# Two graph layers over 200,000 edges: the row of link sums by a TensorE product with ones

**Trace summary.** How to read it: one execution, slowest core, us unless ns; L and a number is a source line. 1 busy time by engine, 2 the same in 40 slices (tenths; PEclk the granted TensorE clock), 3 DMA queues, 4 the chain that set the end, 5 groups by cost and what they waited for, 6 DMA issues and landing times. The chain is left out here.

```text
span 7256.5 us, 117463 instructions
## 1 busy us (share of the span) xinstructions
PE 5913.8 (81%) x25898; PEld 4630.8 (64%) x25898; DVE 4980.2 (69%) x12562; ACT 3061.7 (42%) x10078; POOL 3676.6 (51%) x4022
## 2 busy tenths in 40 slices
PE   8967777777777777777999976888888888888888
PEld 5545556555555565556999965666666666666666
DVE  4557788778877887776777745666666566666667
ACT  3344444444444444442333323444444444444440
POOL 1155555545555555452444455555555556555533
PEclk9979889889988988888999986666666666666669
DMA  5667777777777777773222235666666656666659
GB/s 182 199 205 223 225 226 231 221 219 226 230 222 224 223 228 221 217 227 102 85 85 84 84 101 146 164 164 169 167 169 164 166 161 171 169 168 165 166 142 295
DMA packets 722950, 1312.98 MB, mean 181 GB/s; under 512 B 109087, under 2 KB 502131, under 8 KB 722420
## 3 DMA queue, kind: packets, MB, share of 16 engines
q0 software_dynamic: 200192, 634.41, 32.8%
q1 hardware_dynamic: 416578, 396.48, 18.8%
q10 hardware_dynamic: 105650, 276.43, 10.3%
HBM read 964.16 MB, written 342.73 MB: 180 GB/s over the span
## 5 line engine op out<-in xcount | busy, mean ns | idle before, releaser
L817 PE MATMUL bank<-ev,oh 128*128 128x264 f32 x7040 | 2565.6, 500 | 63.9 <-DVE ev L1289 49.4
L515 POOL DMA_INDIRECT Gf<-kv_tab,srcs x1564 | 1503.7, 961 | 1420.9 <-DVE ev L1289 913.9
L515 POOL DMA_INDIRECT Gf<-ft_tab,srcs x1564 | 1593.6, 1019 | 1125.1 <-DVE ev L1289 685.5
L817 PEld LDWEIGHTS bank<-ev,oh 128*128 128x128 f32 x7040 | 1631.7, 246 | 364.4 <-DVE ev L1289 76.5
L1289 DVE TENSOR_TENSOR ev<-Gf,ex 128x528 f32<-128x528 f32 x1760 | 1229.7, 699 | 2.1 <-ACT ex L679 1.3
L817 PE MATMUL bank<-qs,oht 128*128 128x256 f32 x3520 | 1035.2, 421 | 201.1 <-issue 115.0
L817 PE MATMUL bank<-Gf 128*128 128x128 f32 (+3 forms) x6284 | 1195.0, 343 | 4.5 <-ACT Gf L572 3.3
L611 ACT ACTIVATE absd<-lane,dlocs 128x128 f32<-128x128 f32 x3520 | 1112.4, 388 | 3.8 <-DVE bms L1164 3.8
L817 PEld LDWEIGHTS bank<-Gf 128*128 128x128 f32 x6284 | 936.7, 192 | 170.6 <-issue 98.2
L817 PEld LDWEIGHTS bank<-qs,oht 128*128 128x128 f32 x3520 | 662.6, 209 | 401.4 <-issue 324.7
L1304 DVE SCALAR_TENSOR_TENSOR acc<-acc,same,bank 128x264 f32<-128x264 f32 x1540 | 735.0, 477 | 112.1 <-PE bank L817 72.8
(11 more groups left out here) (158 smaller groups left out, 6307.4 us busy)
## 6 DMA issues: line engine op xcount, KB each, us to landing
sums<-acc ACTq DMA_DIRECT2D x440, 528.0 KB
qs<-q_tab SPq DMA_DIRECT2D x880, 128.0 KB
qs<-dst_tab SPq DMA_DIRECT2D x880, 128.0 KB
Gf<-sums SPq DMA_DIRECT2D x196, 132.0 KB, 2.3
kv_tab<-Gf SPq DMA_DIRECT2D x98, 260.0 KB, 2.1
Gf<-in_x SPq DMA_DIRECT2D x196, 128.0 KB, 2.2
Gf<-kv_tab,srcs POOLq DMA_INDIRECT x1564
Gf<-ft_tab,srcs POOLq DMA_INDIRECT x1564
```

The lines of the kernel that those rows point to most:

```text
L515: pool.indirect_dma_start(out=rows[layer][:, m % SLOTS[layer], k, :], out_offset=None, in_=tab, in_offset=bass.IndirectOffsetOnAxis(ap=src ...
L817: return nc.tensor.matmul(o, a, r, start=first, stop=end)
```

**Starting point.**

- median of 3 runs: 7268.32 us (7267.3 to 7272.77)
- the profiled execution's own time, and its span: 7258.39 us, 7256.5 us
- busy PE (matmul) / PEld (weight load): 5913.8 us (81%) / 4630.8 us (64%)
- busy DVE (VectorE): 4980.2 us (69%)
- busy ACT (ScalarE): 3061.7 us (42%)
- busy POOL (GpSimd): 3676.6 us (51%)
- mean granted TensorE clock, share of full speed: 0.808
- 1000 to 3200 us (layer 0): PE, DVE, ACT busy; clock: 1687.77, 1745.97, 1048.56 of 2200 us; 0.90
- 4100 to 5500 us (layer 1): PE, DVE, ACT busy; clock: 1131.91, 827.20, 575.41 of 1400 us; 0.67

**Computes.**

```python
# layer 0
score = jnp.einsum('ehd,ehd->eh', K[src], Q[dst]) / np.sqrt(HD) + edge_bias
m = jax.ops.segment_max(score, dst, num_segments=n)
ex = jnp.exp(score - m[dst])
denom = jax.ops.segment_sum(ex, dst, num_segments=n)
out = jax.ops.segment_sum((ex / denom[dst])[:, :, None] * V[src], dst, num_segments=n)
# layer 1
e = jax.nn.leaky_relu(el[src] + er[dst], 0.2)
m = jax.ops.segment_max(e, dst, num_segments=N)
e = jnp.exp(e - m[dst])
s = jax.ops.segment_sum(e, dst, num_segments=N)
out = jax.ops.segment_sum(feat[src] * (e / s[dst])[:, :, None], dst, num_segments=N)
```

**Change tried.** ScalarE's activation that copies the transposed links out of PSUM no longer sums each partition into `wa`, and the tile `wa` is gone. TensorE makes the first of the three rows by a product of a column of ones with `arep`, the untransposed links, where it had transposed `wa`; the other two rows are made as before. It stands behind the same wait.

```diff
@@ sbuf tiles
-        wa = sb("wa", [P, 1])
@@ scalar
             def links(B):

                 act.wait_ge(E_["pat"], B.c + 1)
-                act.activation(ats[:, 0:P], bank[7][:, 0:P], ACT.Copy,
-                               accum_out=wa[:, 0:1]).then_inc(E_["ats_made"], 1)
+                copy(ats[:, 0:P], bank[7][:, 0:P], E_["ats_made"])
@@ tensor
             def row_values(B):

                 pe.wait_ge(E_["scan_a"], 2 * B.c + 2)
-                for q, v in enumerate((wa[:, 0:1], scan1[:, P - 1:P], scan2[:, 0:1])):
+                mm(bank[7][0:1, 0:P], ones[:, 0:1], arep[:, :])
+                for q, v in ((1, scan1[:, P - 1:P]), (2, scan2[:, 0:1])):
                     m = tr(bank[7][0:1, q * P:(q + 1) * P], v)
                 m.then_inc(E_["rows_mm"], 1)
```

**Predicted.** No engine was taken to bound a block alone, but a chain passing between engines, with pauses at most seams. Layer 0's 7 plus layer 1's 12 less ScalarE's 10 gave plus 9 us: 7277 us, range 7238 to 7308 us.

**Outcome.** New time over old: 1.0039, so close to no change.

The changed kernel takes 7296.41 us in the median (7262.84 to 7308.61), beside 7266.48 us of the kernel before on the same chip (7253.65 to 7273.26). The ratio is 1.0039, with a 95% interval of 1.0027 to 1.0050: 28 us slower, 20 to 36.

A forecast was written before the change was run, and what follows sets the result against it.

The forecast's parts named there:

- the sum: Whole kernel: 7 us for layer 0 plus 12 for layer 1 less 10 for ScalarE, plus 9 us or 0.12%.
- its price: TensorE's group of the row: the product adds one pass of 128 columns, 0.11 us per block at full clock.
- its shares: Portions on the path: 0.6 of the pass in layer 0, nearly all in layer 1, a quarter at most for ScalarE.
- ScalarE loses a READ_ACCUMULATOR of 0.19 us per block: ScalarE ahead of ats: 220 x 0.19, 42 us, come off an idle engine; a quarter at most counts, minus 10 us.
- The opposite case: ScalarE's seam work gates TensorE's next spread: all 42 us count, the extra pass hides, about 7228 us; no own chance given.
- TensorE's added work is one further pass of 128 columns: Between scans and row copy: an f32 product takes two passes, a transposition one; 0.38 less 0.27, 0.11 us per block.
- The clock is the full one in both layers: TensorE at the row's group: full clock in both layers because the seam's pause comes just before; pass priced at 0.11 us.
- The slower of the two other ways: Pass costs in every block, ScalarE's part gives nothing, more at half clock: 7300 us; no own chance given.
- In layer 0 VectorE waits for the row's copy in 0.6 of the blocks: Layer 0: VectorE waits for the copy in 50 of about 83 blocks; 110 x 0.11 x 0.6 is 7 us.
- in layer 1 nearly all of the pass counts: Layer 1: TensorE itself waits for the scan ending the pause; nearly all of 110 x 0.11, 12 us.
- The place of the pauses may shift: Seams between blocks: the pauses of several microseconds may move, by more than the predicted sum; no own chance given.

The follow-up runs named there:

- the first four of them: Against the kernel before: ScalarE's part alone, 0.9993; TensorE's part alone, 1.0049; product ahead of the scans' wait, 1.0030; product behind the transpositions, 1.0059.

**Why the prediction was right in range and too small in size.**

The change made the kernel slower by 28 us (20 to 36), ratio 1.0039, because the product with ones keeps TensorE 0.30 us longer per block at the full clock and 0.40 us at the lower one, in 220 blocks, on an engine that the blocks in part wait for. The prediction was 9 us slower, 7277 us, with a range of 7238 to 7308 us. The range, 70 us wide, held the 7296.41 us and the side was right. But it gave "within 0.2%" the larger chance (0.42) over "slower" (0.34), and slower it was. That the sum came as near as 19 us is in part luck: its price was less than half of the true one, and its shares were too high.

- **ScalarE loses a READ_ACCUMULATOR of 0.19 us per block, 42 us in all, of which a quarter at most counts.** Right in kind. With ScalarE's sum taken out and TensorE's single transposition kept (of another column, so that the sum of links is left out) the kernel took 0.9993 of before (0.9982 to 1.0004): 5 us less (13 less to 3 more) of the 10 counted. The 42 us themselves were too many: the read overlapped the copy in front of it by about 0.1 of its 0.19 us, and ScalarE's busy time fell by 19 us. ScalarE sat idle ahead of that copy anyway, for 283.1 us in 46 blocks before and 320.2 us in 50 after, by the remote wait in 1000 to 3200 us. The opposite case, that all 42 us count and the kernel becomes faster, was wrong.
- **TensorE's added work is one further pass of 128 columns, 0.11 us per block.** This is the step that failed, the size of a term. The pass does cost that at the full clock: two transpositions in place of one lengthened the group of the row (TensorE's operations that make it) by 0.12 us in a block without a wait. But the product lengthened it by 0.30 us. The price was read off two transpositions in a row, 0.38 less 0.27 us, and carried over to a product; what it left out are the weight loads. The load of a transposition's column ran under the matmul ahead of it (0.22 us early), and that of the ones, and the one behind it, did not: the load path stood idle for 0.34 and 0.22 us, and about one load's 0.08 us came on top at either end of the product. With two transpositions of a column in place of the product, as many passes but no product, the kernel took 1.0008 of before (0.9993 to 1.0023), with the product 1.0039. The Trainium skill, "TensorE: Matmul & The Clock Gate", section "Part 2: What happens when you issue a matmul", says that loads are pulled ahead of matmuls in flight where row groups (strips of 32 rows of the array) don't conflict or the load goes to the background buffer. The trace agrees for the transpositions, and shows a product of one column for which it does not happen; none of these runs says which of the two conditions failed, if it was one of them.
- **The clock is the full one in both layers, since the seam's pause comes just before.** Wrong. In 101 of 220 blocks, 62 of them in layer 1, the row's transpositions ran at the lower level, 1.2 GHz; the mean granted clock of layer 1 was 0.63 to 0.67. The pause ahead of them did not bring the full clock. At that level a further pass cost about 0.2 us and the product 0.40 us. The slower of the two other ways, 7300 us with "more at half clock", came nearer to the 7296.41 us than the sum did, but not for its reason: it let one cheap pass be paid in every block, where about half of a much dearer group was paid.
- **In layer 0 VectorE waits for the row's copy in 0.6 of the blocks; in layer 1 nearly all of the pass counts.** Right in kind: both layers pay, 13 us and 23 us by the two profiles. If the measured prices of both clock levels are put into the prediction's own shares, they give 22 us for layer 0 and 39 us for layer 1, and less the 5 us of ScalarE 56 us, twice the 28 measured. So the shares were taken too high: with ScalarE's sum put back and only TensorE's part changed, the kernel took 36 us more (23 to 49) of some 76, about a half. Two errors stood against each other, the larger in the price.
- **The place of the pauses may shift, by more than the sum.** No such shift shows. In layer 1 the first scan's wait without a local releaser was 524.5 us in 87 blocks before and 537.1 us in 86 after (4300 to 6800 us). And the time followed TensorE's work: with the product made twice, which adds 0.51 us per block at the full clock instead of 0.30, the kernel took 1.0116 of before (1.0085 to 1.0147), 84 us more.

An expectation behind the experiments failed as well: that a product moved ahead of the wait for the scans is out of the stretch between the scans and the copy of the row, and costs nothing there. With the product moved ahead of the wait for the scans the kernel still took 1.0030 of before (1.0014 to 1.0045), though the copy then followed the scans of layer 1 after 0.68 us in the median, against 0.89 us before and 1.19 us with the change. Against two kernels on the same chip that have the product behind the wait, the move was worth 14 to 24 us by the middle values, with intervals that overlap. In layer 0 TensorE comes to the group when the scans are long done, in all but 19 of 110 blocks, and then the product stands between the scans and the copy wherever it is in the group, and in front of TensorE's next work. What layer 1 still pays for a product that went under the pause is open: one profile of each kernel doesn't resolve some 10 us per layer.

The 84 us of the doubled product fit the same share within the spread. It adds 0.51 us in the blocks at the full clock and 0.82 us in those at the lower one, some 144 us. Taken at the share of 36 in 76, less ScalarE's 5 us, that is an estimate of 63 us, at the lower end of the measured 62 to 107.

**What to carry to other kernels.**

Before you give TensorE a small product in place of another engine's work, count its whole stay and not its passes: an f32 product has two where a transposition has one, and the loads on both sides of a product with a single column of weights may lose their overlap. Price it at the clock at which the blocks run: here the same product cost 0.30 us at the full clock and 0.40 us at the lower one, and nearly half of the blocks were at the lower one. Where two records of an engine overlap, what goes with one of them is what it adds to the end and not its length. What a busy engine gets is paid in part, what an idle one is freed of hardly at all: here 19 us off ScalarE were worth about 5 us, and some 76 us on TensorE cost 36 us. Moving work ahead of a wait helps in the blocks in which that wait is what holds the engine, and need not bring back all even there.

**What the runs showed of the hardware.**

- The load of a one-column f32 product, and the load after it, start only with their passes: idle of the load path of 0.34 and 0.22 us around the product, 0.22 and 0.22 us where it stood behind the transpositions, while the same 128x1 load of a transposition stood up to 0.22 us ahead. At the granted clock of 0.50 (1.2 GHz) it was the same, with 0.68 and 0.43 us of idle around the product. A second product straight behind the first added 0.21 us, its two passes, and no gap.
- ScalarE's activation with a sum left two records, the copy with 0.28 us and the read of the sum with 0.19 us, and they overlapped by 0.11 us in one block. Without the sum ScalarE's busy time was 19 us less in 220 blocks.
- In layer 1 before the change the first scan started 4.3 us behind the recorded end of the transposition of S in the median block (in one of them it is recorded at 5002.03 us with 0.27 us, the scan at 5007.19), though the waits name no engine for it ("remote"). TensorE had nothing recorded between 5003.65 and 5007.97 us. What holds it was not found, and none of the experiments moved it: VectorE's remote wait there was 502 to 542 us in the first four of them, 4300 to 6800 us.
- Chips differ more than the change did: the same kernel before took 7336.7 us on one and 7259.87 us on another, 1.1% apart. Only ratios to runs on the same chip say anything at this size.
